# A decoder stack of Mamba, attention and experts on 8 cores: the front, masks, gates and order rebuilt, and the first expert layer's second product moved to GpSimd

### What is the reference?

```python
x = x + mamba(layernorm(x))        # in_proj, depthwise conv of 3, silu, x_proj, dt_proj, scan over 64 steps, out_proj
x = x + xattn0(layernorm(x), ctx, mask)      # 16 heads of 64, causal and key mask
x = x + ffn0(layernorm(x))                   # 8 experts, top 2, silu(gate) * up, then down
x = x + attn1(layernorm(x))                  # 16 heads of 8, rope, causal
x = x + xattn1(layernorm(x), ctx)            # 16 heads of 8, causal
x = x + ffn1(layernorm(x))                   # 8 experts, top 2, relu(x W1 + b1) W2 + b2
# in mamba
delta, b, c = split(u @ x_proj_w)            # delta is 256 wide, b and c 16 each
delta = softplus(delta @ dt_proj_w + dt_proj_b)
h = exp(d_t * a) * h + d_t * b_t * u_t ;  y_t = sum_s h * c_t
# in ffn0, for every expert
hidden = silu(x @ w_gate) * (x @ w_up)
```

### Which lines change?

The front: the convolution and its silu are done for one stream at a time; x_proj and dt_proj are two loads and two products (u by x_proj, a copy out of PSUM, then by dt_proj), in place of the fused matrix. The scan's restart at each sequence is a zero in the decay tile, in place of a huge step size written into delta. The mask is one operation in place of two. The layer norm's epsilon comes from three extra columns of the statistics. The gates of the experts are a sigmoid of the difference of the two best logits, from ScalarE in two operations, and three operations on VectorE. In the first expert layer ScalarE also copies the second half of the rows, halved, to SBUF ahead of the tanh, and GpSimd makes the product. TURNS and WARM are new for all engines.

```diff
 PACKS = {
-    "steps": (("w_xd", NC * DI), ("w_dt", NC * DI)),
+    "x_proj": (("w_xd", NC * DI),),
+    "dt_proj": (("w_dt", NC * DI),),
...
 def layer_norm(t, l):
-    return [(name, t, l) for name in ("stats", "spread_of", "eps", "norm")]
+    return [(name, t, l) for name in ("stats", "spread_of", "norm")]
...
 WARM = {
-    ("gate_y", 0): 2,
-    ("probs", 0, 0, 0): 2,
+    ("norm", 0, 2): 1,
+    ("probs", 0, 0, 0): 5,
     ("project1", 0): 2,
-    ("spread", 0, 1): 2,
-    ("up", 0, 0, 0): 2,
+    ("spread", 0, 1): 5,
+    ("turn_out", 0, 2): 2,
     ("up", 0, 1, 0): 2,
-    ("context", 1, 0): 1,
-    ("gate_y", 1): 5,
-    ("norm", 1, 4): 1,
-    ("project1", 1): 2,
+    ("context", 1, 0): 2,
+    ("keys0", 1, 0): 4,
+    ("norm", 1, 1): 2,
     ("up", 1, 0, 0): 2,
     ("up", 1, 1, 0): 2,
-    ("values0", 1, 0): 1,
...
             load("w_in")
+            load("x_proj")
             load("mamba")
-            load("steps")
+            load("dt_proj")
+            sp.dma_start(mask_in[:], a["mask"].partition_broadcast(P)).then_inc(mask_loaded, 16)
...
+            def x_proj(t):
...
+                pe.wait_ge(u_ready, NC * (t + 1))
                 for m in range(NC):
                     for c in range(NC):
-                        ins = mm(ps[:, 7, m * DI:(m + 1) * DI], w_xd[:, c, m * P:(m + 1) * P], w_dt[:, c, :], c == 0, c == NC - 1)
+                        ins = mm(bank(7)[:, m * P:(m + 1) * P], w_xd[:, c, m * P:(m + 1) * P], u_act[:, c, cols(t)], c == 0, c == NC - 1)
...
+            def steps_of(t):
...
+                pe.wait_ge(soft_step[t], 1)
                 for m in range(NC):
                     for c in range(NC):
-                        ins = mm(ps[:, (0, 7)[t], m * P:(m + 1) * P], w_step[:, c, m * P:(m + 1) * P], u_act[:, c, cols(t)], False,
-                                 m == NC - 1 and c == NC - 1)
+                        ins = mm(bank(BANKS * t)[:, m * P:(m + 1) * P], w_dt[:, c, m * P:(m + 1) * P], dt_low[:, c, cols(t)], False, m == NC - 1 and c == NC - 1)
...
-                        ins = act.activation(decay[:, s % RING, i, c, :], delta[:, c, cols(t)], ACT.Exp, scale=a_neg[:, c, n:n + 1])
+                        ins = act.activation(later(decay[:, s % RING, i, c, :]), later(delta[:, c, cols(t)]), ACT.Exp, scale=a_neg[:, c, n:n + 1])
...
             def up(t, m, e):
...
                 if m == 0:
                     if e >= RING:
                         act.wait_ge(h0_done[t], e - RING + 1)
+                    elif t == 0 and e == 0:
+                        act.wait_ge(scan_done[1], STEPS)
+                    act.mul(upper[:, t, e % RING, :], at(t, e % RING)[:, C0 * P:2 * C0 * P], 0.5)
                     act.activation(gated[:, t, e % RING, :], at(t, e % RING, C0 * P), ACT.Tanh, scale=0.5).then_inc(tanh_done[t], 1)
...
+            for t in range(STREAMS):
+                for c in range(NC):
+                    act.wait_ge(inproj_done, t * NC + c + 1)
+                    act.activation(u_conv[:, c, cols(t)], bank(raw_bank(t, c), P), ACT.Identity, bias=b_conv[:, c:c + 1],
+                                   scale=w_conv[:, c, 1:2]).then_inc(conv_mid, 1)
+            def open_inputs(t):
+                for c in range(NC):
+                    act.wait_ge(conv_done, t * NC + c + 1)
+                    act.activation(u_act[:, c, cols(t)], u_conv[:, c, cols(t)], ACT.Silu).then_inc(u_ready, 1)
+            open_inputs(0)
+            act.wait_ge(inproj_done, 5)
             act.activation(gate_act.rearrange("p c t -> p (c t)"), bank(6), ACT.Silu).then_inc(gate_ready, 1)
+            open_inputs(1)
             act.preload_act_table_set("natural_log_exp_and_others")
...
+            def act_of_expert(t, m, e):
+                if m == 0:
+                    pool.wait_ge(silu_done[t], e + 1)
+                    if e >= RING:
+                        pool.wait_ge(down_done[t], e - RING + 1)
+                    pool.tensor_tensor(hidden[t][:, e % RING, 0:C0, :].rearrange("p c t -> p (c t)"), gated[:, t, e % RING, :], upper[:, t, e % RING, :],
+                                       ALU.mult).then_inc(h0_done[t], 1)
...
             def act_of_expert(t, m, e):
-                if m == 0:
-                    after("silu", t, e)
-                    if e >= RING:
-                        dve.wait_ge(down_done[t], e - RING + 1)
-                    dve.tensor_tensor(hidden[t][:, e % RING, 0:C0, :].rearrange("p c t -> p (c t)"), gated[:, t, e % RING, :],
-                                      at(t, e % RING)[:, C0 * P:2 * C0 * P], ALU.mult).then_inc(h0_done[t], 1)
-                elif e % 2 == 1:
+                if m == 1 and e % 2 == 1:
```

More of the change, by code:

```diff
@@ L59 @@
 HALF, ROW, IDENT, ONES = 1, 2, 4, 10
+WARM_SET, RATES_SET, MASKS_SET = 1, 2, 3
 K_CAUSAL = 0
@@ L78, in scan_constants @@
     j = np.arange(S)[None, :]
-    k[:, K_CAUSAL:K_SEL] = np.where(j > i, np.float32(NEG), np.float32(0))
+    k[:, K_CAUSAL:K_SEL] = np.where(j > i, np.float32(-1), np.float32(0))
     k[:, K_SEL:] = np.arange(P)[:, None] % (2 * N) == np.arange(2 * N)[None, :]
@@ L114 @@
 }
-FRONT = ("w_in", "steps")
+FRONT = ("w_in", "x_proj", "dt_proj")
 STREAMS = NP
@@ L137, in experts @@
         if i == 0:
-            steps += [(name, t, m) for name in ("route", "top2", "lead", "places")]
-        if i == 1:
-            steps.append(("place_row", t, m))
+            steps += [(name, t, m) for name in ("route", "top2", "lead", "places", "picks", "pick_gap")]
         if m == 0 and 1 <= i <= E:
@@ L143, in experts @@
         if i == 1:
-            steps += [(name, t, m) for name in ("gates", "gate_sum")]
+            steps.append(("gates", t, m))
         if 1 <= i <= E and (m == 1 or i == 1):
             steps.append(("act", t, m, i - 1))
-        if i == 1:
-            steps += [(name, t, m) for name in ("gate_first", "gate_second", "gate_rows", "gate_done")]
         if m == 1 and i == GATE_SLOT - 1:
@@ L193, in program @@
     if t == 1:
-        steps += [(name, t, j) for name in ("keys0", "values_c", "context") for j in range(2)]
-    steps += [(name, t) for name in ("steps", "bc_high", "bc_rest", "skip", "bc_next", "bc_low", "rates", "delta", "du", "far")]
+        steps += [("turn_ctx", t)] + [(name, t, j) for name in ("keys0", "values_c", "context") for j in range(2)]
+    steps += [(name, t) for name in ("x_proj", "bc_high", "steps", "bc_rest", "skip", "bc_next", "bc_low", "rates", "masks", "delta", "du")]
     steps += scan(t) + [("sum_y", t), ("gate_y", t)]
@@ L347, in build @@
         sel = sb("sel", [96, 2 * N], BF16)
-        ident16 = sb("ident16", [P, P], BF16)
+        far16 = sb("far16", [P, P], BF16)
         turn16 = sb("turn16", [P, P + 2 * S], BF16)
         early = sb("early", [P, 4, NC, T])
-        u_conv, w_step, rows_of_dt, dt_e = (early[:, i] for i in range(4))
+        u_conv, dt_low, rows_of_dt, dt_e = (early[:, i] for i in range(4))
         b_dt, ones_row = rows_of_dt[0:1, 0, :], rows_of_dt[0:1, 1, 0:P]
@@ L446, in cols, with later @@
             return slice(t * P, (t + 1) * P)
+        def later(x):
+            return x.rearrange("p (b t) -> p b t", t=S)[:, :, 1:]
         def norm_bank(l):
@@ L453, in context_bank, with raw_bank, bc_psum @@
             return ((3, 1), (2, 0))[t][j]
+        def raw_bank(t, c):
+            return ((2, 3), (5, 4))[t][c]
+        def bc_psum(t):
+            return ps[0:96, 2, 0:P] if t == 0 else ps[0:96, 7, 2 * P:3 * P]
         def inflow_bank(t, s):
@@ L535, in in_proj, with turn_ctx @@
                 ins.then_inc(inproj_done, 1)
-            def turn_ctx():
+            def turn_ctx(t):
                 pe.wait_ge(ctx_loaded, 16)
[L539 to L546, removed]
-                        ins = mm(ps[:, 7, m * DI:(m + 1) * DI], w_xd[:, c, m * P:(m + 1) * P], w_dt[:, c, :], c == 0, c == NC - 1)
+                pe.wait_ge(conv_done, 2 * NC)
+                for i in range(STREAMS):
+                    ins = pe.transpose(ps[:, 4, i * P:(i + 1) * P], ctx_in[:, i, :], ident)
                 ins.then_inc(inproj_done, 1)
@@ L551, in step_bias @@
                 for m in range(NC):
-                    mm(ps[:, (0, 7)[t], m * P:(m + 1) * P], b_dt[:, m * P:(m + 1) * P], ones_row, m == 0, False)
-            def step_rates(t):
+                    mm(bank(BANKS * t)[:, m * P:(m + 1) * P], b_dt[:, m * P:(m + 1) * P], ones_row, m == 0, False)
+            def x_proj(t):
+                if t == 0:
+                    pe.wait_ge(loaded["x_proj"], 16)
+                else:
+                    pe.wait_ge(soft_step[0], 1)
+                pe.wait_ge(u_ready, NC * (t + 1))
@@ L563, in step_inputs @@
+                if t == 0:
+                    ins.then_inc(dt_done[t], 1)
+                    pe.wait_ge(loaded["mamba"], 16)
                 for c in range(NC):
-                    ins = mm(bc, w_xbc[:, c, :], u_act[:, c, cols(t)], c == 0, c == NC - 1)
-                return ins
```

(100 more changed lines are left out.)

129 lines of the change are left out of this document (44 added, 85 removed), and 20 rows, old and new, of the table TURNS.

### What did one profiled run look like?

One profiled execution on the slowest core, in us unless ns is written; L12 is line 12 of the kernel. 1 busy time (PEld: TensorE's weight loads), 2 busy tenths in 40 slices (PEclk: granted clock), 3 DMA queues, 4 the chain that ended last, 5 costly groups with the idle time before them and its releaser, 6 DMA issues.

```text
span 165.5 us, 3614 instructions; the slowest of 8 cores (162.3 to 165.5 us)
## 1 busy us (share of the span) xinstructions
PE 149.6 (90%) x1382; PEld 117.8 (71%) x1382; DVE 118.8 (72%) x339; ACT 74.8 (45%) x202; POOL 38.5 (23%) x57
## 2 busy tenths in 40 slices
PE   6987696998797899999999999996999999899993
PEld 2666464875385675989977689684778788698993
DVE  2268949897999998749966886886766763655581
ACT  3274976817885970424251161261037135162400
POOL 6200353760696575200203001003000200100000
PEclk9999969999999999999999999999699999999999
DMA  4799999996000000000000000000000000000001
GB/s 99 212 316 335 330 355 343 357 330 240 0 4 0 4 2 0 0 4 0 6 0 4 0 0 4 0 2 0 0 6 0 4 0 4 0 0 0 0 0 36
DMA packets 2195, 12.40 MB, mean 75 GB/s; under 512 B 377, under 2 KB 1026, under 8 KB 1666
## 3 DMA queue, kind: packets, MB, share of 16 engines
q1 hardware_dynamic: 2032, 12.14, 22.7%
q10 hardware_dynamic: 146, 0.03, 0.1%
HBM read 12.04 MB, written 0.13 MB: 74 GB/s over the span
## 4 chain that ended last, share of the span: by engine, by line
PE 45%; issue 24%; DVE 14%; POOL 6%; DMA 4%; ACT 4%; SPq 1%; POOLq 0%; DVEq 0%
PE ps L507 42%; DVE swept L1105 6%; DMA pack_front<-in_steps 4%; POOL swept L999 4%; PE ps L693 2%; DVE ps L1094 1%; ACT scores L906 1%; POOL rstd L976 1%; DVE xn L1074 1%; PE ps L521 1%; DVE row_sum L1197 1%; ACT decay L867 1%; DVE row_max L1188 1%; DVE scores L1264 1%; DVE scores L1209 1%
## 5 line engine op out<-in xcount | busy, mean ns | idle before, releaser
L507 PE MATMUL ps<-xT,pack_moe 128*128 128x128 f32 x256 | 34.3, 279 | 0.0
L507 PEld LDWEIGHTS ps<-xT,pack_moe 128*128 128x128 f32 x256 | 30.9, 192 | 3.1 <-issue 2.6
L999 POOL TENSOR_TENSOR swept<-swept,c_copy 128x512 f32<-128x512 f32 x14 | 17.7, 1269 | 21.7 <-DVE swept L1105 20.8
L867 ACT ACTIVATE decay<-late,pack_mamba 128x128 f32<-128x128 f32 x64 | 20.3, 394 | 5.1 <-DVE late L1153 5.1
L976 POOL TENSOR_TENSOR rstd<-var_eps,half 128x1 f32<-128x1 f32 x12 | 6.6, 549 | 63.4 <-DVE var_eps L1070 63.4
L1105 DVE TENSOR_TENSOR_SCAN swept<-decay,ps 128x512 f32<-128x512 f32 x16 | 19.4, 1214 | 0.6
L507 PE MATMUL ps<-swept,ident 128*128 128x256 f32 x54 | 16.4, 423 | 3.4 <-POOL swept L999 2.1
L1371 DVE SCALAR_TENSOR_TENSOR x_res<-ps,gate,x_res 128x128 f32<-128x128 f32 x32 | 11.0, 346 | 9.8 <-PE ps L507 9.5
L507 PEld LDWEIGHTS ps<-swept,ident 128*128 128x128 f32 x54 | 9.6, 200 | 8.8 <-POOL swept L999 4.6
L507 PE MATMUL ps<-warm 128*128 128x512 bf16 x40 | 14.2, 454 | 1.2 <-DVE warm L1383 1.2
L845 ACT COPY xT<-ps 128x128 f32<-128x128 f32 x12 | 3.2, 264 | 26.3 <-PE ps L521 26.3
(11 more groups left out here) (164 smaller groups left out, 260.8 us busy)
## 6 DMA issues: line engine op xcount, KB each, us to landing
pack_moe<-in_moe SPq DMA_DIRECT2D x1, 4120.0 KB, 34.5
pack_moe<-in_moe SPq DMA_DIRECT2D x1, 3076.0 KB, 22.5
pack_attn<-in_attn SPq DMA_DIRECT2D x1, 1088.0 KB, 12.3
pack_keys<-in_keys SPq DMA_DIRECT2D x1, 1024.0 KB, 9.9
pack_attn<-in_attn SPq DMA_DIRECT2D x1, 514.0 KB, 23.2
pack_front<-in_steps SPq DMA_DIRECT2D x1, 512.0 KB, 7.4
pack_attnx<-in_attnx SPq DMA_DIRECT2D x1, 385.0 KB, 13.1
pack_shape<-in_shape SPq DMA_DIRECT2D x1, 326.0 KB, 10.2
```

The source lines that it names most:

```text
L507: return pe.matmul(out_ap, lhsT, rhs, start=start, stop=stop)
L867: ins = act.activation(decay[:, s % RING, i, c, :], delta[:, c, cols(t)], ACT.Exp, scale=a_neg[:, c, n:n + 1])
L999: pool.tensor_tensor(weighed[:, s % RING], state[:, s % RING], c_rows, ALU.mult).then_inc(hc_done[t], 1)
```

### What were the times without the change?

| what | value |
|---|---|
| time, median of 3 runs | 167.24 us (166.39 to 168.47) |
| the profiled execution's own time | 167.26 us |
| span of the profile, slowest core | 165.5 us |
| spans of the 8 cores | 162.3 to 165.5 us |
| mean granted clock of the cores | 0.979 to 1.0 |
| busy, TensorE matmul / VectorE / ScalarE / GpSimd | 149.6 / 118.8 / 74.8 / 38.5 us |
| matmuls on the zero tile | 40 of 454 ns |

### What happened to the run time?

New time over old: 0.9612, so faster.

| what | before | after |
|---|---|---|
| time, median | 167.06 us (166.39 to 168.47, 4 runs) | 160.38 us (160.26 to 160.44, 4 runs) |
| ratio, 95% interval | | 0.9612 (0.958 to 0.9644) |
| span of the profile, slowest core | 165.5 us | 158.7 us |
| spans of the 8 cores | 162.3 to 165.5 us | 157.4 to 158.7 us |
| busy, TensorE / VectorE / ScalarE / GpSimd | 149.6 / 118.8 / 74.8 / 38.5 us | 143.5 / 108.5 / 81.7 / 51.4 us |

The account below looks back on a forecast made before the run. It took the front's wait for weights and a serial chain, then a nearly full TensorE, as the bounds. Sum: 167.2 - 1.9 (front) - 1.0 (stream 1's experts) - 1.0 (gates, epsilon, order, less fillers) = 163.3 us, range 160.0 to 166.5.

Parts of the forecast that it names:

- The front: Ahead of the first scan: the step product done at 11.7 instead of 13.58 us, gain 1.9 us, none taken back later.
- the third term: Mostly on VectorE: smaller gates, missing epsilon and new order, with three more filler matmuls taking some back, gain 1.0 us.
- The step that failed: First expert layer: TensorE is busy 27.89 of 28 us, so taking the second product from VectorE saves nothing by itself.
- the relief: Stream 1's experts, where VectorE also carries stream 0's attention: taking the product from VectorE gains perhaps 1 us.
- The product on GpSimd: First expert layer: the second product takes about 0.65 us on GpSimd, half of its 128x512 product of 1.28 us.
- ScalarE's copy: First expert layer: ScalarE takes on a copy of about 0.38 us an expert.
- The longer way: First expert layer: up to hidden grows by some 0.7 us, covered by two further experts' rows, about 2.8 us.
- the way to 169 us: TensorE waits 0.3 us for each of 16 experts and the clock falls in the gaps; slower by over 2%: 0.07.
- a microsecond or two either way: TensorE's slices where the clock fell to 0.6 may move or go, worth a microsecond or two either way.

### Why the prediction came true, and where its sum was wrong

The main cause: the second product of the first expert layer left VectorE, and TensorE no longer waited for it. With that one thing put back the kernel took 163.5 us instead of 160.4, so it is 3.1 of the 6.7 us, in the changed order and with the changed fillers. The other part is in two steps that lean on one another: the rebuilt front, masks and gates (2.25 us, 167.98 to 165.73 with the new fillers and the old order) and the new order (2.3 us, 165.73 to 163.5), most of the latter a clock that no longer fell. The fillers alone cost 0.6 us, but in the finished kernel their places are worth 2.0 us. (These steps sum to 7.0 us, since the kernel before took 167.4 us in the runs beside them.)

The direction held and the range of 160.0 to 166.5 us did, but only just, and partly by luck: the 163.3 us of the sum were 2.9 us too many. About 2 us of that are the product and about 2 us the clock, and they were offset by the third term: smaller gates, no epsilon, new order, less the new fillers were put at 1.0 us, and at full clock they cost about half a microsecond.

- The step that failed: taking the second product from VectorE was to save nothing by itself, since TensorE is busy 27.89 of 28 us. That was said of stream 0's experts, and there the move gave 1.6 us. In stream 1's experts the relief was put at 1 us and gave 1.5; the whole move was put at 1.0 us and was worth 3.1. The busy time of TensorE's matmuls hides waits: after the change the same 28 us are as full (27.74 us) and hold 330 matmuls instead of 305. With the product on VectorE the same four down matmuls are shown as 0.71 us instead of 0.61, and the weight loads waited 1.6 us for the product in 20 us. An expert of stream 0 took 1.51 to 1.58 us, in the kernel before too, and 1.34 us once the product was on GpSimd. VectorE was the limit there: from 72 to 82 us it was busy 9.13 of 10 us with the product put back, and 7.75 us after. In stream 1's experts it was not full (9.33 of 14 us from 92 to 106 us); there the product stood behind other work in its queue, and from 84 to 112 us the weight loads waited 2.8 us for it. The Trainium skill, "Trainium Kernel Development and Optimization", section Best Practices, says to judge the distance to the roofline by the MFU (the share of the peak rate that the matmuls reach) and the busy share of the weight loads, and not by that of the matmuls. The traces agree. Between 64 and 84 us, with the product put back on VectorE (behind the length of 20.00 us stand the busy times of the matmuls, the weight loads, VectorE, ScalarE and GpSimd):

```profile
64.00:84.00 20.00, 19.22 (x251) 17.07 (x250) 14.16 (x44) 7.75 (x19) 1.92 (x4) 1.00 0.01 2
```

With it on GpSimd, the same columns:

```profile
64.00:84.00 20.00, 19.95 (x264) 18.41 (x264) 12.18 (x38) 10.14 (x28) 8.97 (x13) 1.00 0.01 2
```

So the weight loads (PEld) rise from 17.07 to 18.41 us. In the kernel before, on a core at full clock, the matmuls were busy 19.86 us in that stretch, as good as full, and the weight loads 17.58.
- That it was not the PSUM bank, which the copy frees earlier, is shown: with the copy kept and only the product taken by VectorE from SBUF the kernel took 164.0 us. That it was not just the product's place behind the add in VectorE's queue is shown too: ahead of the add it took 163.4 us. Not shown is what an order made anew for the product on VectorE would give.
- The product on GpSimd was put at 0.65 us and took 0.73, and ScalarE's copy at 0.38 and took 0.38. The longer way was indeed covered by the order, and the way to 169 us (TensorE waiting 0.3 us an expert) did not come about: between 64 and 84 us TensorE waited for no product. The Trainium skill, "GPSIMD Engine Reference", section Engine selection, gives elementwise products to VectorE, GpSimd being about twice as slow for two inputs. The traces agree on the ratio (0.73 against 0.41 us, 1.8 times) and show that the slower engine was still the better one here, as it was idle and VectorE was not.
- The front was to give 1.9 us, with silu of stream 0 done near 9 us and the step product at 11.7 us. This step held. As the mean of the eight cores, silu of stream 0 ended at 9.1 us, the softplus behind the step product started at 12.16 us instead of 13.96, and the first scan at 15.62 us instead of 17.70. On the slowest core the product was done at 12.8 us: there x_proj started only at 9.9 us, as w_in had landed at 7.1 us and in_proj, ScalarE's pass of the convolution for both streams and the silu stand in between. None of the lead was lost later, as the prediction said: with the rebuilt steps and all else alike, the first scan came 2.2 us earlier, and the kernel was 2.25 us faster.
- "The smaller gates, the missing epsilon and the new order bring about 1 more" did not hold at full clock. The way from the first scan to the last add took a core at full clock 143.86 us without the rebuilt steps and 143.93 with them, so the gates, the mask and the norm gave nothing that can be seen there (they were not run apart). The order gave 0.6 us behind the first scan and took 0.35 us ahead of it, and the new fillers cost 1.0 us (142.86 to 143.86).
- The clock was given "a microsecond or two either way" and left out of the sum. It was worth about 2 us, 2.3 in the profile of the kernel before (165.5 us on the slowest core, 163.2 on the slowest of those that kept the clock), and always in the same direction: before, every run had two to eight cores at a mean of 0.979 to 0.99; after, in all four runs, none was below 0.999. The drops followed stretches in which TensorE stood idle for part of the time. Before, on the slowest core:

```profile
core 0: us, PE busy (x) PEld busy (x) DVE busy (x) ACT busy (x) POOL busy (x), PEclk, DMA share, GB/s
...
18.00:20.00 2.00, 1.14 (x12) 0.95 (x9) 1.90 (x3) 2.00 (x7) 1.27 (x1) 1.00 1.12 363
20.00:22.00 2.00, 2.00 (x5) 1.65 (x6) 1.97 (x3) 2.00 (x8) 1.27 (x1) 0.53 0.87 291
...
114.00:116.00 2.00, 1.03 (x6) 0.41 (x4) 1.13 (x6) 0.27 (x1) 1.42 (x3) 0.93 0.00 0
116.00:118.00 2.00, 2.00 (x10) 1.78 (x12) 0.99 (x4) 0.00 (x0) 0.08 (x1) 0.50 0.00 0
```

TensorE was busy 1.14 of 2 us, and in the next 2 us the granted clock was 0.53, almost wholly the lower of its levels (1.2 of 2.4 GHz); from 114 us, where it waited for a layer norm, it was busy 1.03 of 2 us, and then came 2 us at 0.50. After, the same place in the front reads 2.00 of 2 us at 18 us, behind two groups of five and four fillers (at 14.37 and 16.99 us) in place of one of two (at 16.21 us). The new order has no stretch like that from 114 us; its least busy one near there reads 1.45 of 2 us at 110 us, with a filler at 108.21 us, at a clock of 1.00 throughout:

```profile
18.00:20.00 2.00, 2.00 (x18) 1.88 (x17) 1.97 (x3) 1.05 (x3) 1.35 (x2) 1.00 1.01 358
...
110.00:112.00 2.00, 1.45 (x17) 1.19 (x17) 1.75 (x8) 0.00 (x0) 0.55 (x1) 1.00 0.04 8
```

The fillers alone did not do it (167.98 us: the first drop went, the one near 115 us stayed), nor the order alone (with the fillers of before 162.4 us, with the clock at 0.5 from 16 to 20 us on its slowest core). In these runs it took both.

### What carries over to other kernels?

Do not read "TensorE is busy 99%" as "VectorE's load is free": follow one round of the loop in the timeline, and compare its period (here 1.51 to 1.58 us) with TensorE's own work in it (1.34 us). Then look at the engine that TensorE waits for in that round: here VectorE had no idle time in it, and moving one operation to an idle engine paid even at 1.8 times its duration, since it then ran beside the matmuls. On many cores, where the slowest counts, put the clock into the sum: take a core that kept it and the slowest one from the same run, and judge fillers only together with the order they are placed in. Do not compare one core of one kernel with one core of another by their absolute times: their starts alone put up to 1.4 us between cores. Take the mean of all cores, or the way between two instructions of one core.

### What did the runs show that was not expected?

- Freeing a PSUM bank earlier by a copy was worth nothing here: 164.0 us with the copy and the product on VectorE, 163.5 without the copy. The copy costs ScalarE 0.38 us an expert.
- Fillers at the right places in one order can cost in another: the same 31 fillers gained 2.0 us in the new order, mostly through the clock, and lost 0.6 us in the old.
- The lead won ahead of the first scan was not lost on the 144 us behind it: with the old front, masks and gates a core at full clock took 143.86 us from its first scan to its last add, with the rebuilt ones 143.93.
- The list of waits showed TensorE waiting 0.3 us for the product in 20 us of the kernel before, and taking the product away made a round of that stretch 0.2 us shorter for each of several experts in a row. The period of the rounds showed it, the list did not.
